# The last block of a graph layer, multiplied in two halves of 256 rows

**Trace summary.** The page is one execution under the profiler, slowest core; times in us unless marked ns, Lnnn a source line. Parts: engine busy times, 40 slices in busy tenths (PEclk is TensorE's granted clock), DMA queues, the critical chain, the costliest instruction groups (busy, mean ns, idle before and its releaser), DMA issues.

```text
span 1500.5 us, 33763 instructions
## 1 busy us (share of the span) xinstructions
PE 1451.8 (97%) x11974; PEld 1095.7 (73%) x11974; DVE 1006.9 (67%) x2878; ACT 928.0 (62%) x2272; POOL 118.3 (8%) x199
## 2 busy tenths in 40 slices
PE   7489999999999999999999999989999999999997
PEld 6378888888888888888888888874454545454543
DVE  7887888788888878888887888772433343334332
ACT  3799999999999999999999999940000000000000
POOL 1001100010010001001000100000000000000000
PEclk9699999999999999999999999999999999999999
DMA  9977998678778868886887782041000000000000
GB/s 170 113 75 81 119 108 96 84 87 96 93 79 96 93 85 88 95 93 80 95 95 84 87 96 37 19 114 48 21 15 21 14 21 14 21 14 21 14 14 14
DMA packets 99470, 101.68 MB, mean 68 GB/s; under 512 B 4448, under 2 KB 66656, under 8 KB 99424
## 3 DMA queue, kind: packets, MB, share of 16 engines
q0 software_dynamic: 33792, 67.11, 45.0%
q1 hardware_dynamic: 65632, 33.97, 8.7%
HBM read 289.74 MB, written 12.65 MB: 202 GB/s over the span
## 4 chain that ended last, share of the span: by engine, by line
PE 93%; DVE 2%; ACT 2%; DMA 1%; issue 1%; POOL 0%; SPq 0%; DVEq 0%; POOLq 0%; ACTq 0%
PE acc L622 60%; PE pack_ps L696 30%; ACT level_ring L439 1%; PE pack_ps L581 1%; PE turn_ps L718 1%; PE acc L731 1%; DVE words L779 1%; DVE wh_top L787 1%; DMA s_and_t<-words 1%; DMA s_row<-s_and_t 0%; PE turn_ps L707 0%; ACT factors L474 0%; DMA factors<-in_x 0%; PE acc L570 0%; DVE words L836 0%
## 5 line engine op out<-in xcount | busy, mean ns | idle before, releaser
L439 ACT ACTIVATE level_ring<-s_row,cols 128x256 fp8e4<-128x256 f32 x2048 | 829.5, 495 | 0.0
L622 PE MATMUL acc<-factors,edge_ring 128*128 128x259 f16 x4096 | 548.2, 274 | 20.5 <-DVE edge_ring L914 18.4
L622 PE MATMUL acc<-factors,level_ring 128*128 128x259 f16 x4096 | 547.8, 274 | 0.0
L696 PE MATMUL pack_ps<-adj_space,factors 128*128 128x512 fp8e4 x2048 | 452.4, 380 | 4.1 <-issue 4.1
L622 PEld LDWEIGHTS acc<-factors,edge_ring 128*128 128x128 fp8e4 x4096 | 365.7, 98 | 70.0 <-issue 21.2
L622 PEld LDWEIGHTS acc<-factors,level_ring 128*128 128x128 fp8e4 x4096 | 366.3, 98 | 48.6
L696 PEld LDWEIGHTS pack_ps<-adj_space,factors 128*128 128x128 f16 x2048 | 201.0, 98 | 237.1 <-issue 7.6
L907 DVE TENSOR_TENSOR level_ring<-level_ring,edge_ring 128x1024 uint16<-128x1024 uint16 x256 | 171.5, 690 | 110.0 <-ACT level_ring L439 99.7
L1073 DVE TENSOR_SCALAR adj_space<-words 128x512 uint16 (+1 forms) x448 | 96.4, 291 | 152.0 <-PE pack_ps L696 151.9
L581 PE MATMUL pack_ps<-pack_w,adj_space 128*128 128x32 bf16 x960 | 170.7, 178 | 0.0
L914 DVE TENSOR_TENSOR edge_ring<-edge_ring,level_ring 128x1024 uint16<-128x1024 uint16 x256 | 166.7, 684 | 0.0
(11 more groups left out here) (97 smaller groups left out, 651.4 us busy)
## 6 DMA issues: line engine op xcount, KB each, us to landing
adj_space<-in_adj POOLq DMA_DIRECT2D x64, 1024.0 KB, 14.4
factors<-in_x SPq DMA_DIRECT2D x8, 512.0 KB, 7.2
s_row<-s_and_t SPq DMA_DIRECT2D x32, 128.0 KB, 3.1
rows_x<-in_x SPq DMA_DIRECT2D x32, 128.0 KB, 2.1
x_rows<-rows_y SPq DMA_DIRECT2D x32, 128.0 KB, 9.8
x_parts<-parts SPq DMA_DIRECT2D x32, 128.0 KB, 4.4
factors<-x_parts SPq DMA_DIRECT2D x8, 512.0 KB, 4.5
level_ring<-x_rows SPq DMA_DIRECT2D x16, 256.0 KB, 2.8
```

The costliest lines, as they stand in the source:

```text
L439: a = act.activation(level_bytes[:, h % MASK_SLOTS, j, :], s_row[:, slot, :], ACT.Relu, bias=t_big[:, h * HALF + j:h * HALF + j + 1], scal ...
L622: m = pe.matmul(acc[a][:, 0:WIDE_ROW], mask, factors[:, neg, jj, 0:WIDE_ROW], start=(jj == 0), stop=(jj == NJ - 1))
L696: m = pe.matmul(pack_ps[slot][:, :], factors[:, 0, jj, part * F:(part + 1) * F], ring_1_bytes[:, c, j, :], start=(jj == 0 and part == 0), ...
```

**Timings so far.**

- median of 3 executions: 1503.33 us (1502.51 to 1504.44)
- profiled execution: 1502.18 us, span 1500.5 us, granted TensorE clock 0.985
- TensorE products busy: 1451.8 us, 97% of the span
- TensorE weight loads busy: 1095.7 us, 73%
- VectorE busy: 1006.9 us, 67%
- ScalarE busy: 928.0 us, 62%
- products of layer two (L696) in the chain that ended last: 30% of the span
- products of layer one (L622) in it: 60% of the span

**Task.**

```python
def layer_1(x, adj, weight, bias):          # adj 8192x8192, weight 256x128
    a = adj.astype(x.dtype)
    deg = jnp.sum(a, axis=1, keepdims=True)
    x1 = a @ x / deg
    return jnp.concatenate([x1, x], axis=1) @ weight + bias

x = layernorm(x + elu(softmax(where(adj > 0, leaky_relu(s[:, None] + t), -9e15)) @ (x @ W)))
x = layernorm(x + layer_1(x, adj, weight, bias))
```

**Change tried.** The last block (n = NR - 1) is taken out of TensorE's loop together with the block ahead of it. In the new function `last_block` it is multiplied twice over all tiles: first rows 0 to 255 (q = 0), then rows 256 to 511 (q = 1), each with products of 256 columns, into different PSUM buffers. The weight tiles are loaded again for the second half, so the block has 256 weight loads and 256 products. The projection of the first half stands after the first chunk of the second half. ScalarE waits and copies half by half. VectorE, GpSimd and SyncE keep their instructions.

```diff
--- before.py
+++ after.py
@@ -528,13 +528,24 @@
                     cs = slice(q * GROUP, (q + 1) * GROUP)
                     act.activation(sums_turned[:, cs], pack_ps[slot][:, cs], ACT.Copy).then_inc(sum_copied, 1)
 
+            def copy_last_sums():
+                act.wait_ge(proj1_ok, PAIR * (NR - 1))
+                for q in range(PAIR):
+                    cs = slice(q * GROUP, (q + 1) * GROUP)
+                    act.wait_ge(mask1_used, UPG * NR + RING_1 + q)
+                    act.activation(sums_turned[:, cs], pack_ps[1 - q][:, cs], ACT.Copy).then_inc(sum_copied, 1)
+
             for n in range(2):
                 copy_turned_1(n, n == 0)
                 copy_sums(n, n, n == 0)
-            with act.Fori(1, NR // 2) as m:
+            with act.Fori(1, NR // 2 - 1) as m:
                 for slot in range(2):
                     copy_turned_1(2 * m + slot)
                     copy_sums(2 * m + slot, slot)
+            copy_turned_1(NR - 2)
+            copy_sums(NR - 2, 0)
+            copy_turned_1(NR - 1)
+            copy_last_sums()
 
 
         @block.tensor
@@ -719,13 +730,13 @@
                                   start=True, stop=True)
                 m.then_inc(proj_x_ok, 1)
 
-            def project_sums(n, first=False):
+            def project_sums(n, first=False, qs=range(PAIR)):
 
                 if first:
                     pe.wait_ge(neg_added, TPG * NG)
                 else:
                     pe.wait_ge(y1_ok, PAIR * n)
-                for q in range(PAIR):
+                for q in qs:
                     pe.wait_ge(sum_copied, PAIR * n + q + 1)
                     for b in range(TPG):
                         m = pe.matmul(acc[q][:, b * F:(b + 1) * F],
@@ -743,13 +754,40 @@
                     if c == 2:
                         project_x(n, first)
 
+            def last_block():
+                n = NR - 1
+                for q in range(PAIR):
+                    cs = slice(q * GROUP, (q + 1) * GROUP)
+                    pe.wait_ge(sum_copied, PAIR * (n - 1 + q))
+                    for c in range(UPG):
+                        if q == 0:
+                            pe.wait_ge(mask1_ok, UPG * n + c + 1)
+                        for j in range(UNIT):
+                            jj = c * UNIT + j
+                            for part in range(2):
+                                m = pe.matmul(pack_ps[1 - q][:, cs], factors[:, 0, jj, part * F:(part + 1) * F],
+                                              ring_1_bytes[:, c, j, cs], start=(jj == 0 and part == 0),
+                                              stop=(jj == NJ - 1 and part == 1))
+                        if q == 0 or c == UPG - 1:
+                            m.then_inc(mask1_used, 1)
+                        if q == 0 and c == 0:
+                            project_sums(n - 1)
+                        if q == 0 and c == 1:
+                            turn_rows(n, 1, NR // 2)
+                        if q == 0 and c == 2:
+                            project_x(n)
+                        if q == 1 and c == 0:
+                            project_sums(n, qs=(0,))
+                project_sums(n, qs=(1,))
+
             pe.wait_ge(words_ok, UPG * NR)
             block_1(0, 0, 1, first=True)
             block_1(1, 1, 1, second=True)
-            with pe.Fori(1, NR // 2) as m:
+            with pe.Fori(1, NR // 2 - 1) as m:
                 for slot in range(2):
                     block_1(2 * m + slot, slot, m + 1)
-            project_sums(NR - 1)
+            block_1(NR - 2, 0, NR // 2)
+            last_block()
 
 
         @block.vector
```

**Outcome.** Change in run time: -0.17%.

| | before | after |
|---|---|---|
| median of 20 executions | 1503.57 us (1500.78 to 1505.92) | 1501.17 us (1498.29 to 1504.15) |
| ratio of the times | | 0.9983, 95% interval 0.9976 to 0.9989 |
| profiled execution's span | 1500.5 us | 1500.5 us |
| last block: first product to last product | 29.85 us | 30.63 us |
| last product to end of the span | 10.40 us | 7.02 us |

The kernel is 2.4 us faster at the median, and the stretch that the change touches is 2.60 us shorter in the traces. The prediction's numbers were 1500.7 us and 2.65 us. The first two rows of the table come from many executions, the others from one trace of each kernel. The interval of the ratio, 0.9976 to 0.9989, is a gain of some 1.7 to 3.6 us: it holds 2.65 us, but can't tell it from 2 or 3 us, and it reaches to both sides of 0.2%. A span is given to 0.1 us, so a tail can be off by 0.05 us.

What follows compares the result with a forecast made beforehand. TensorE's mask products were taken to bound the last block, followed by a tail of two finishing chains. Taking one chain out gives 3.29 - 0.44 - 0.2 = 2.65 us off 1503.33 us: 1500.7 us, range 1499.5 to 1502.4 us.

Steps and rivals of the forecast that it cites:

- what leaves the tail: Tail after the last product: one of two chains of residual, statistics and normalisation goes, saving 3.29 us.
- one chain as long as the first one was: After the last product: what remains was claimed to be a single finishing chain, as long as the first half's before.
- The moved projection: Last block on TensorE: the first half's projection goes between the products, costing 0.44 us, half of 0.89 us.
- The added products and loads: Last block: 256 products of 256 columns replace 128 of 512, with twice the weight loads; 0.2 us, within 0 to 0.5.
- The sum: Last block and tail: 3.29 - 0.44 - 0.2 = 2.65 us gained, of 1503.33 us.
- the likeliest case: Whole kernel: a time within 0.2% of the one before, chance 0.66.
- the reason given for the cheap loads: Last block: a 98 ns weight load hides under a 256-column product of 107 to 109 ns, as in layer one.
- The case held against the forecast: Last block: f16 loads do not hide, 128 added ones cost 98 ns each, 12.5 us, about 1513.4 us; given little chance.
- The early store: Last block: the first half is stored under the second half's products, some 14 us; no separate size given.
- The masks: Last block: all masks are there before the half passes could want them; no cost in the sum.

**Why the prediction was nearly right, and which step was not.**

The main cause of the measured gain: one of the two finishing chains (residual, statistics, normalisation of 256 rows) no longer stands behind the last product. In the kernel before, the normalisations of the two halves start 3.29 us apart, both in the tail; after the change the first stands under the last 96 products and the tail is 7.02 us in place of 10.40 us. The cause was shown by putting the chain back: with the products split as in the change but the first half projected only at the end, the last block and its tail took 39.70 us, against 37.65 us with the change and 40.25 us before. That kernel took 1502.99 us against 1503.13 us before (ratio 1.0001, 0.9992 to 1.0011), while the change gives 1501.17 against 1503.57 us (0.9983, 0.9976 to 0.9989).

- The forecast of what leaves the tail was 3.29 us, the distance between the two normalisations; the tail lost 3.38 us. The rest is the copy, which starts 0.02 us after the last product instead of 0.11 us. With the loops left early and nothing else changed, the tail was 10.30 us against 10.40 us, and the time the same (ratio 0.9998, 0.9989 to 1.0007). So "one chain as long as the first one was" was 0.09 us too long.
- The moved projection was put at 0.44 us, half of a whole one's 0.89 us. It measured 0.45 us between the products.
- The added products and loads were put at 0.2 us, within 0 to 0.5 us. They cost 0.33 us, so this term was too small by 0.13 us: the last block takes 30.63 us, less 0.45 us for the projection, against 29.85 us.
- The sum, 3.38 - 0.45 - 0.33 = 2.60 us, against 2.65 us forecast. The errors of 0.09 and 0.13 us nearly cancel, and that is luck, though both are small. The measured median, 1501.17 us, lies in the range of 1499.5 to 1502.4 us, and on the near side of 0.2%, as the likeliest case had it; the interval of the ratio reaches past 0.2% (0.9976), so which side it is on is not settled.
- The step that does not carry is the reason given for the cheap loads: that a load of 98 ns hides under a stream of 107 ns. At 256 columns it can't be told from a better one, as 98 ns do fit under the measured 109.2 ns. But it would make anything narrower than 98 ns dear, and that is not so. With the second half multiplied in quarters of 128 columns, 256 products took 14.31 us, 55.9 ns each, and the added 128 products and loads again cost 0.33 us, though the profile still records 98 ns for each load. The 98 ns is a recorded duration and not the distance that two loads need; at 128 columns the recorded loads overlap one another. How long a load really occupies TensorE is not shown, only that it fits into 55.9 ns. The case held against the forecast, that each added load costs its 98 ns (12.5 us in all), came from the same reading. It has no ground here, and its sum was off too: 12.5 us in place of 0.2 us gives 1513.0 us, not 1513.4 us.
- The price of an added product follows from three widths. Groups of 32 products of 512 columns take 6.91 us (215.8 ns each), 160 of 256 columns 17.47 us (109.2 ns), 224 of 128 columns 12.52 us (55.9 ns). With the granted clock at 1.00 in all three stretches, the 2.4 GHz level, each is its columns at that clock (213.3, 106.7, 53.3 ns) and 2.5 to 2.6 ns more. So 128 added products cost 0.33 us at either width, which is the term that was taken as 0.2 us out of a range of 0 to 0.5 us. The Trainium skill gives this sum, N / 2.4 + 2.5 ns, in "TensorE: Matmul & The Clock Gate", section "Back-to-back issue gap", for what it calls the isolated gap of one product, with no budget for a load; the traces agree with it here for a sustained stream with a load ahead of every product. The same section of the Trainium skill gives some 81 ns at 128 columns and 131 ns at 512 as the sustained spacing of products with loads; the 55.9 and 215.8 ns measured here differ, and the measurement decides.
- The early store was named in the change but not in the sum, and rightly. With the first half's store held until both halves were normalised, the last block and its tail took 38.22 us against 37.65 us with the change, in one trace of each. A late pair costs 0.57 us, but the kernel before did not pay it, since its first store went out under the second chain.
- The masks were there in time, as forecast: the chain that ended last has no wait on VectorE inside the last block.

Neither profiled span shows the gain: both are 1500.5 us. The part ahead of layer two's first turning of rows scattered by 2.60 us between the two traces (1027.28 and 1029.88 us), and by more over all kernels run (1026.11 us at the earliest). That this is not the change's doing is read from the kernel with both halves projected last, which has the same code up to the last block and was there at 1026.23 us. Of the 2.60 us, 2.11 us arise before 118 us, where the granted clock from 75 to 112.5 us was 0.88 in the trace after and 0.95 in the one before; kernels with the same code up to the last block show either value. What lowers the clock in some executions stays open.

**What to carry to other kernels.**

When a loop works one block behind, its last block has a tail with nothing over it; split that block so that all but one piece's finishing chain runs under the products of the next piece, and add up the chain that leaves the tail, the work moved between the products, and a few nanoseconds per added product (2.6 ns here). Read the pace of products from the chain's time divided by their number, and never from the mean duration of a load or a product. A gain of 0.2% needs the repeated times for its verdict and a fixed stretch of the trace for its explanation; whole spans scatter by as much.

**What the hardware showed that was not expected.**

Weight loads of 128x128 f16 sustain one every 55.9 ns beneath products of 128 columns, while each is recorded with 98 ns; whether they could come closer together still, no run here shows. Each halving of the width, from 512 to 256 and for half of the block to 128 columns, cost 0.33 us for its 128 added products. The recorded mean of a product is no distance either: 380 ns at 512 columns, 273 at 256, 219 at 128, while the distance between two fell from 215.8 to 109.2 and 55.9 ns. The record is some 164 ns longer than the distance at every width. The profile models the ends of products, so these 164 ns say nothing certain about the engine; they only show that a recorded duration must not be used as a price.
